# Residual of graph attention: elu plus one in one VectorE call, x added on GpSimd, norm factors ahead of the adj load

## The chip, the cores and the metric

One NeuronCore of a Trainium2 chip runs the whole kernel. The metric is the device time of one execution in microseconds, median of the runs. Engines by their names in the profile: PE is TensorE, DVE is VectorE, ACT is ScalarE, POOL is GpSimd, SP only issues transfers.

## The reference

For 16 batches of 512 tokens with 128 features, a graph attention layer with residual, then a mixture of 8 experts with top 2 routing per batch. Weights, biases and the mean over tokens for the router are left out here.

```python
h = layernorm(x)                              # x: (16, 512, 128)
Wh = h @ W.T
e = leaky_relu((Wh @ a1)[:, :, None] + (Wh @ a2)[:, None, :], 0.2)
attention = softmax(where(adj > 0, e, -9e15))
x = x + elu(attention @ Wh)                   # the residual that is changed
h = layernorm(x)
x = x + layernorm(sum_of_two_experts(h) + h) * gamma + beta
```

## The kernel before

A batch is held as 128 partitions by 4 tiles (T) of 128 columns; the adjacency rows of a batch are 4 tiles of 128x512. Everything is written out engine by engine: each engine has its own program, in order, and semaphores join them (`wait_ge` waits for a count, `then_inc` counts when an instruction ends; `waits_met` is a semaphore count that the engine does by itself after a wait). Each engine's attention loop is a software pipeline: `step(half, n)` does the parts of several batches, and `pipeline` runs the first and the last steps unrolled and those between in a hardware loop over pairs of batches.

What a batch n goes through in the loop:

- VectorE: statistics for the first norm (`stats1`, three steps ahead), the mask -2^53 where adj is zero (`make_mask`, one step ahead, from adj in bf16), per tile the masked row `masked_max`, which adds the mask to the spread destination score in PSUM and takes the row maximum; then per tile the logit, the larger of two shifted copies (`logits`).
- GpSimd: `norms(n + 2)` makes the factors 1/sqrt(variance) of the first norm of batch n + 2 and, in the same calls of 4 or 8 columns, those of the second norm five batches earlier; `row_shifts(n)` makes two shifts per row from the source score and the row maximum (src_alpha, z_max, z_alpha, z_pos, row_max, shift_neg, shift_pos, each 128x4); `load_adj(n + 2)` issues the load of adj, which casts to bf16, on GpSimd's own queue.
- ScalarE: `leaky_part`, the negative branch of the leaky relu, per tile, from shift_neg; `probs`, the exponential per tile; `copy_wh`, which scales the projection by the norm's factors into `whx`; `scale_x2`, the second norm; `exp_h`, the exponential of the attended rows.
- TensorE: transposes, projections, and the attention times Wh (`attend`).

The tail of a batch lies in later steps: in VectorE's step n, `invert_sums` and `normalize` turn the attended sums of batch n - 1 into `h_att`; ScalarE's `exp_h` makes `h_exp = exp(h_att)`; and in VectorE's next step, for batch n - 2, two calls make the residual: `residual_pos` (L730), `x1_part = max(h_att, 0) + x`, and `residual_neg` (L738), `x1_all = min(h_exp, 1) + x1_part`. The sum is x + elu + 1; the second norm removes the one, and the end subtracts it with `beta_less_one`. `stats2` takes the statistics of x1. VectorE's order in a step is: maximum 2 of n, residual_pos, maximum 3, residual_neg, stats2 of n - 2, stats1 of n + 3, mask of n + 1, invert_sums, logits 0, normalize, logits 1 and 2, maxima 0 and 1 of n + 1, logits 3. GpSimd's order is load_adj, norms, row_shifts. Maxima are counted from 0 in the code, so "the third maximum" is tile 2.

## Time and profile before

| | us |
|---|---|
| median of 3 runs (lowest to highest) | 298.63 (297.75 to 301.1) |
| the profiled execution | 300.65 |
| its span, first to last instruction | 298.9 |
| mean granted TensorE clock, share of full speed | 0.978 |
| busy: TensorE, VectorE, ScalarE, GpSimd | 263.3, 241.8, 229.9, 165.4 |

The attention loop takes roughly the first 165 us of the span, the experts the stretch from 190 us on, with the router between them. A busy share is a mean over such stretches; what a change in the loop is worth is read from the loop.

### The profile page before, as it was taken

Reading aid. Unit: us, or ns where it says so; the run is one execution under the profiler, and the core shown is the slowest. Engines: PE = TensorE matmul, PEld = TensorE weight load, DVE = VectorE, ACT = ScalarE, POOL = GpSimd, SP = SyncE. Lnnn points to the kernel's source line nnn. Section 1 sums busy time; section 2 is a strip of 40 time slices with the busy share of each in tenths; the row PEclk is TensorE's granted clock in tenths of the full one; section 3 lists DMA queues with packets and bytes.
Section 4 is the critical chain, followed back from the end, with each engine's and each line's share of the span. In section 5 each row is a group of like instructions: output and inputs, shape, how many; then the busy total and the mean of one; then the engine's idle time right before and its main releaser. Section 6 shows DMA issues by size and latency. Waiting matters only on the chain. (4 is left out here: it accounts for less than half of the span.)

```text
span 298.9 us, 7855 instructions
## 1 busy us (share of the span) xinstructions
PE 263.3 (88%) x1958; PEld 237.2 (79%) x1959; DVE 241.8 (81%) x689; ACT 229.9 (77%) x498; POOL 165.4 (55%) x392
## 2 busy tenths in 40 slices
PE   7696978998889888988897798999999999999990
PEld 5576968897878877978796685689999999999990
DVE  4587899999999999999798976565768787778766
ACT  2366578989989988899788875779779888788670
POOL 3686467686667666876845852114443244432375
PEclk9979799999999999999999899999999999999998
DMA  6999432556367556665301000465464655556313
GB/s 105 174 293 168 66 43 69 98 112 152 71 143 168 113 118 155 140 136 138 83 0 37 35 1 0 164 218 168 142 186 153 201 174 169 175 170 198 107 37 105
DMA packets 47070, 37.26 MB, mean 125 GB/s; under 512 B 2849, under 2 KB 41153, under 8 KB 47041
## 3 DMA queue, kind: packets, MB, share of 16 engines
q1 hardware_dynamic: 38176, 27.49, 29.1%
q0 software_dynamic: 8864, 9.45, 20.4%
q8 instruction: 11, 0.18, 0.3%
q14 instruction: 19, 0.15, 0.1%
HBM read 29.57 MB, written 4.20 MB: 113 GB/s over the span
## 5 line engine op out<-in xcount | busy, mean ns | idle before, releaser
L1450 PE MATMUL banks<-whx,prob_t 128*128 128x129 f32 x512 | 65.6, 277 | 0.0
L1450 PEld LDWEIGHTS banks<-whx,prob_t 128*128 128x128 f32 x512 | 61.7, 194 | 0.0
L1434 PE MATMUL banks<-ident,logit 128*128 128x128 f32 x256 | 40.1, 292 | 19.3 <-DVE logit L701 18.2
L1153 ACT ACTIVATE leaky<-masked_dst,shift_neg 128x512 f32<-128x512 f32 x64 | 44.5, 722 | 8.9 <-POOL shift_neg L512 8.9
L1434 PEld LDWEIGHTS banks<-ident,logit 128*128 128x128 f32 x256 | 29.8, 148 | 26.7 <-DVE logit L701 17.8
L701 DVE SCALAR_TENSOR_TENSOR logit<-masked_dst,shift_pos,leaky 128x512 f32<-128x512 f32 x64 | 47.4, 749 | 4.3 <-ACT leaky L1153 3.8
L1183 ACT ACTIVATE prob_t<-banks 128x512 f32<-128x512 f32 x64 | 36.9, 606 | 11.9 <-PE banks L1434 11.7
L689 DVE CUSTOM_DVE_ANT_0 masked_dst<-mask,banks 128x512 f32<-128x512 bf16 x64 | 42.2, 682 | 2.1 <-PE banks L1411 1.0
L1319 ACT ACTIVATE logit<-logit,nb,rstd 128x128 f32<-128x128 f32 x60 | 24.8, 484 | 15.1 <-POOL nb L611 15.1
L606 POOL TENSOR_SCALAR veps<-mv 128x4 f32<-128x4 f32 x15 | 5.8, 387 | 48.9 <-DVE mv L1020 45.3
L1623 PEld LDWEIGHTS banks<-w2s,masked_dst 128*128 128x128 f32 x256 | 29.8, 192 | 0.6
L1623 PE MATMUL banks<-w2s,masked_dst 128*128 128x128 f32 x256 | 29.9, 275 | 0.0
L1608 PE MATMUL banks<-x2t_hi,w_pair 128*128 128x512 f32 x64 | 26.8, 419 | 0.6 <-issue 0.5
L1623 PEld LDWEIGHTS banks<-w2s,leaky 128*128 128x128 f32 x224 | 26.1, 192 | 0.6
L1623 PE MATMUL banks<-w2s,leaky 128*128 128x128 f32 x224 | 26.2, 275 | 0.0
L484 POOL TENSOR_TENSOR rstd<-sums,minus_half 128x8 f32<-128x8 f32 (+1 forms) x17 | 25.9, 1525 | 0.3
L1002 DVE TENSOR_TENSOR logit<-banks,x_all 128x512 f32<-128x512 f32 x15 | 10.4, 691 | 19.1 <-ACT logit L1319 12.7
L1610 PE MATMUL banks<-x2t_hi,w_pair 128*128 128x512 f32 x64 | 25.3, 395 | 0.0
L1194 ACT ACTIVATE x2s<-x_all,nb,rstd 128x128 f32<-128x128 f32 (+1 forms) x52 | 21.4, 484 | 4.7 <-POOL nb L490 4.6
L1609 PE MATMUL banks<-x2t_lo,w_pair 128*128 128x512 f32 x64 | 24.9, 389 | 0.0
L436 POOL DMA_DIRECT2D adj_sb<-in_adj_dram x16 | 13.8, 861 | 18.6 <-DVE mask L675 17.9
L1411 PE MATMUL banks<-ident,whx 128*128 128x128 f32 x128 | 19.3, 296 | 3.1 <-ACT whx L1144 2.2
(172 smaller groups left out, 577.5 us busy)
## 6 DMA issues: line engine op xcount, KB each, us to landing
adj_sb<-in_adj_dram POOLq DMA_DIRECT2D x16, 512.0 KB, 5.8
w_pair<-w_parts SPq DMA_DIRECT2D x31, 256.0 KB, 2.7
x_all<-in_x_dram SPq DMA_DIRECT2D x16, 256.0 KB, 4.5
w2r<-in_L_ffn_W_dram SPq DMA_DIRECT2D x32, 128.0 KB, 2.1
out_dram<-prob_t SPq DMA_DIRECT2D x15, 256.0 KB, 2.3
x_all<-x2s SPq DMA_DIRECT2D x13, 256.0 KB, 2.3
x_rows<-in_x_dram SPq DMA_DIRECT2D x8, 256.0 KB, 3.1
w_parts<-in_L_ffn_W_dram SPq DMA_DIRECT2D x1, 1024.0 KB, 9.0
```

Of the source, the lines that this page charges most:

```text
L484: nc.gpsimd.tensor_tensor(rstd[:, kinds, :], sums[:, 1, kinds, :], minus_half[:].unsqueeze(1).to_broadcast([P, 2, T])[:, kinds, :], ALU.po ...
L689: nc.vector.tensor_tensor_reduce(out=masked_dst[:, t, :], in0=mask[:, t, :], in1=dst_ps, scale=1.0, scalar=-3e38, op0=ALU.add, op1=ALU.max ...
L701: nc.vector.scalar_tensor_tensor(out=logit[:, t, :], in0=masked_dst[:, t, :], scalar=shift_pos[:, t:t + 1], in1=leaky[:, t, :], op0=ALU.ad ...
L1153: nc.scalar.activation(leaky[:, t, :], masked_dst[:, t, :], ACT.Identity, bias=shift_neg[:, t:t + 1], scale=ALPHA).then_inc(s_leaky, 1)
L1183: nc.scalar.activation(prob_t[:, t, :], lt_ps[t % 2], ACT.Exp).then_inc(s_prob, 1)
L1319: nc.scalar.activation(zn[par][:, tile], zs[par][:, tile], ACT.Identity, bias=nb3[par][:, t:t + 1], scale=rstd3[par][:, t:t + 1]).then_inc ...
L1434: last = nc.tensor.transpose(lt_ps[t % 2][:, c * P:(c + 1) * P], logit[:, t, c * P:(c + 1) * P], ident[:])
L1450: last = nc.tensor.matmul(into[:, 0:D + 1], prob_t[:, t, c * P:(c + 1) * P], whx[par][:, c, 2:WHX], start=(c == 0), stop=(c == T - 1))
L1608: nc.tensor.matmul(hid_ps[kc], lo, x2t_hi[par][:], start=True, stop=False)
L1609: nc.tensor.matmul(hid_ps[kc], hi, x2t_lo[par][:], start=False, stop=False)
L1610: nc.tensor.matmul(hid_ps[kc], hi, x2t_hi[par][:], start=False, stop=True).then_inc(s_hid_ps, 1)
L1623: last = nc.tensor.matmul(y_ps[par][:, t * D:(t + 1) * D], hidden[par][:, kc, t * P:(t + 1) * P], w2s[par][:, kc // FC, kc % FC, :], start ...
```

## The change

- VectorE makes elu plus one in one call, `x1_all = max(min(exp, 1), h_att)`, where it made two calls. For this the attended rows carry one more: `copy_wh` adds 1.0 to whx (so h_att is the old value plus one, since the weights of a row sum to one), and exp_h takes a per-partition bias of -1. The same one in the source and destination scores is taken back in row_shifts by two constants.
- GpSimd adds x to x1_all in a new call, `add_x`, between its factors and its row shifts; it waits for x and for the elu call. That holds for batches 0 to 12; for 13 and 14, whose tails come after the loop, VectorE adds x itself (`add_x_end`), and the last batch keeps its paired calls.
- VectorE's order in a step becomes: elu of n - 2, maxima 2 and 3 of n, stats1, stats2, mask, and then as before.
- GpSimd's order becomes norms, load_adj, add_x, row_shifts; two waits of norms (for ScalarE's last use of the factors' buffers) move down, ahead of the power.
- ScalarE's exp_h moves up by one call, ahead of the third `probs`.

```diff
                     waits_met(pool)
                 nc.gpsimd.dma_start(adj_sb[par][:], adj_dram[b]).then_inc(s_adj[par], 16)
 
+            def add_x(half, n):
+
+                b, h, par = batch_at(half, n)
+                pool.wait_ge(s_x[par], 16 * h + 16)
+                waits_met(pool)
+                pool.wait_ge(s_elu, b + 1)
+                waits_met(pool)
+                nc.gpsimd.tensor_tensor(x1_all[:, b, :], x1_all[:, b, :], x_all[:, b, :], ALU.add).then_inc(s_x1, 1)
+
             def norms(half, n):
 
 
...
                 if past(half, b, 1):
                     pool.wait_ge(s_norm, base)
                 if first:
-                    if past(half, b, 2):
-                        pool.wait_ge(s_wh, T * (b - 1))
                     pool.wait_ge(s_bn1, T * b + T)
                 if second:
                     b2n = b - NORM_LAG
                     if past(half, b2n, 1):
                         pool.wait_ge(s_n2, 3 * b2n)
-                    if past(half, b2n, 2):
-                        pool.wait_ge(s_x2a, (T - V) * (b2n - 1))
                     pool.wait_ge(s_bn2, T * b2n + T)
                 waits_met(pool)
                 nc.gpsimd.tensor_tensor(sums[:, 1, kinds, :], bn[:, kinds, :, 1], bn[:, kinds, :, 4],
...
                     pool.wait_ge(s_n2, 3 * b2n + 1)
                     waits_met(pool)
                     nc.gpsimd.tensor_scalar(nm2[:], nm2[:], -0.5, 0.0, ALU.mult, ALU.add).then_inc(s_n2, 1)
+                if first and past(half, b, 2):
+                    pool.wait_ge(s_wh, T * (b - 1))
+                if second and past(half, b - NORM_LAG, 2):
+                    pool.wait_ge(s_x2a, (T - V) * (b - NORM_LAG - 1))
+                waits_met(pool)
                 pool.wait_ge(s_norm, base + 6)
                 nc.gpsimd.tensor_tensor(rstd[:, kinds, :], sums[:, 1, kinds, :],
                                         minus_half[:].unsqueeze(1).to_broadcast([P, 2, T])[:, kinds, :],
...
                     pool.wait_ge(s_leaky, T * b)
                 pool.wait_ge(s_wh, T * b + T)
                 waits_met(pool)
-                nc.gpsimd.tensor_scalar(src_alpha[:], src, ALPHA, 0.0, ALU.mult, ALU.add).then_inc(s_shift, 1)
+                nc.gpsimd.tensor_scalar(src_alpha[:], src, ALPHA, 2.0 - 2.0 * ALPHA, ALU.mult, ALU.add).then_inc(s_shift, 1)
                 pool.wait_ge(s_md, T * b + T)
                 nc.gpsimd.tensor_tensor(z_max[:], src, dst_max[:], ALU.add).then_inc(s_shift, 1)
                 pool.wait_ge(s_shift, base + 2)
                 waits_met(pool)
                 nc.gpsimd.tensor_scalar(z_alpha[:], z_max[:], ALPHA, 0.0, ALU.mult, ALU.add).then_inc(s_shift, 1)
-                nc.gpsimd.tensor_scalar(z_pos[:], z_max[:], 0.0, 1.0 - ALPHA, ALU.max, ALU.mult).then_inc(s_shift, 1)
+                nc.gpsimd.tensor_scalar(z_pos[:], z_max[:], 2.0, 1.0 - ALPHA, ALU.max, ALU.mult).then_inc(s_shift, 1)
                 pool.wait_ge(s_shift, base + 4)
                 nc.gpsimd.tensor_tensor(row_max[:], z_pos[:], z_alpha[:], ALU.add).then_inc(s_shift, 1)
                 pool.wait_ge(s_shift, base + 5)
...
                 nc.gpsimd.tensor_tensor(rstd2[2][:, u], veps2[:, u], minus_half[:, u], ALU.pow).then_inc(s_n2e, 1)
 
             def step(half, n):
+                if in_range(half, n + 2, KEPT - 1 + NORM_LAG):
+                    norms(half, n + 2)
                 if in_range(half, n + 2) and past(half, n + 2, 2):
                     load_adj(half, n + 2)
-                if in_range(half, n + 2, KEPT - 1 + NORM_LAG):
-                    norms(half, n + 2)
+                if in_range(half, n - 2, KEPT - 1):
+                    add_x(half, n - 2)
                 if in_range(half, n):
                     row_shifts(half, n)
 
...
                 b, h, par = batch_at(half, n)
                 if past(half, b, 1):
                     dve.wait_ge(s_hexp, b)
-                    dve.wait_ge(s_x1, 2 * b - 1)
+                    dve.wait_ge(s_elu, b)
                 dve.wait_ge(s_inv, b + 1)
                 waits_met(dve)
                 nc.vector.tensor_tensor(h_att[:], av_ps[:, :, 0:D], inv_sum[:].unsqueeze(2).to_broadcast([P, T, D]),
                                         ALU.mult).then_inc(s_hatt, T)
 
-            def residual_pos(half, n):
-
-                b, h, par = batch_at(half, n)
-                dve.wait_ge(s_x[par], 16 * h + 16)
-                if past(half, b, 1):
-                    dve.wait_ge(s_x1, 2 * b)
+            def elu_plus_one(half, n):
+
+                b, h, par = batch_at(half, n)
+                dve.wait_ge(s_hexp, b + 1)
                 dve.wait_ge(s_hatt, T * b + T)
                 waits_met(dve)
-                nc.vector.scalar_tensor_tensor(out=x1_part[:], in0=h_att[:].rearrange("p t d -> p (t d)"), scalar=0.0,
-                                               in1=x_all[:, b, :], op0=ALU.max, op1=ALU.add).then_inc(s_x1, 1)
-
-            def residual_neg(half, n):
-                b, h, par = batch_at(half, n)
-                dve.wait_ge(s_hexp, b + 1)
-                dve.wait_ge(s_x1, 2 * b + 1)
-                waits_met(dve)
-                nc.vector.scalar_tensor_tensor(out=x1_all[:, b, :], in0=h_exp[:], scalar=1.0, in1=x1_part[:],
-                                               op0=ALU.min, op1=ALU.add).then_inc(s_x1, 1)
+                nc.vector.scalar_tensor_tensor(out=x1_all[:, b, :], in0=h_exp[:], scalar=1.0,
+                                               in1=h_att[:].rearrange("p t d -> p (t d)"), op0=ALU.min,
+                                               op1=ALU.max).then_inc(s_elu, 1)
+
+            def add_x_end(b):
+                dve.wait_ge(s_x[b % 2], 16 * (b // 2 + 1))
+                dve.wait_ge(s_elu, b + 1)
+                dve.wait_ge(s_x1, b)
+                nc.vector.tensor_tensor(x1_all[:, b, :], x1_all[:, b, :], x_all[:, b, :], ALU.add).then_inc(s_x1, 1)
 
             def stats2(half, n):
                 b, h, par = batch_at(half, n)
-                dve.wait_ge(s_x1, 2 * b + 2)
+                dve.wait_ge(s_x1, b + 1)
                 if past(half, b, 2):
                     dve.wait_ge(s_n2, 3 * (b - 1))
                 waits_met(dve)
...
                                         w1_parts[:, es, 0, :].bitcast(F32), ALU.subtract).then_inc(s_w1lo, 1)
 
             def step(half, n):
+                if in_range(half, n - 2, B - 2):
+                    elu_plus_one(half, n - 2)
                 if in_range(half, n):
                     masked_max(half, n, 2)
-                if in_range(half, n - 2, B - 2):
-                    residual_pos(half, n - 2)
                 if in_range(half, n):
                     masked_max(half, n, 3)
-                if in_range(half, n - 2, B - 2):
-                    residual_neg(half, n - 2)
+                if in_range(half, n + 3):
+                    stats1(half, n + 3)
                 if in_range(half, n - 2, END - 1):
                     stats2(half, n - 2)
-                if in_range(half, n + 3):
-                    stats1(half, n + 3)
                 if in_range(half, n + 1):
                     make_mask(half, n + 1)
                 if in_range(half, n - 1, B - 2):
...
 
             masked_max(0, B - 1, 2)
             masked_max(0, B - 1, 3)
-            residual_pos(0, B - 3)
-            residual_neg(0, B - 3)
+            elu_plus_one(0, B - 3)
+            add_x_end(B - 3)
             moments2_end(B - 3)
             invert_sums(0, B - 2)
             logits(0, B - 1, 0)
             normalize(0, B - 2)
             logits(0, B - 1, 1)
             logits(0, B - 1, 2)
-            residual_pos(0, B - 2)
             logits(0, B - 1, 3)
-            residual_neg(0, B - 2)
+            elu_plus_one(0, B - 2)
+            add_x_end(B - 2)
             invert_tile(0)
             moments2_end(B - 2, invert_tile)
             residual_pos_pair(0)
...
                 act.wait_ge(s_norm, 7 * b + 7)
                 waits_met(act)
                 for t in range(T):
-                    nc.scalar.activation(whx[par][:, t, 0:D + 2], wh_ps[:, t, 0:D + 2], ACT.Copy,
+                    nc.scalar.activation(whx[par][:, t, 0:D + 2], wh_ps[:, t, 0:D + 2], ACT.Copy, bias=1.0,
                                          scale=rstd12[par][:, 0, t:t + 1]).then_inc(s_wh, 1)
 
             def leaky_part(half, n, t):
...
                 b, h, par = batch_at(half, n)
                 act.wait_ge(s_hatt, T * b + T)
                 if past(half, b, 1):
-                    act.wait_ge(s_x1, 2 * b)
-                nc.scalar.activation(h_exp[:], h_att[:].rearrange("p t d -> p (t d)"), ACT.Exp).then_inc(s_hexp, 1)
+                    act.wait_ge(s_elu, b)
+                else:
+                    act.wait_ge(s_dconst, 4)
+                nc.scalar.activation(h_exp[:], h_att[:].rearrange("p t d -> p (t d)"), ACT.Exp,
+                                     bias=minus_one[:]).then_inc(s_hexp, 1)
 
             def last_normalize(t):
                 b = B - 1
                 if t == 0:
                     act.wait_ge(s_hexp, b)
-                    act.wait_ge(s_x1, 2 * b)
+                    act.wait_ge(s_elu, b)
                 act.wait_ge(s_inv, b + t + 1)
-                nc.scalar.activation(h_att[:, t, :], last_av_ps[t][:, 0:D], ACT.Copy,
+                nc.scalar.activation(h_att[:, t, :], last_av_ps[t][:, 0:D], ACT.Copy, bias=-1.0,
                                      scale=inv_sum[:, t:t + 1]).then_inc(s_hatt, 1)
 
             def last_exp(q):
...
                     leaky_part(half, n, 3)
                 if in_range(half, n):
                     probs(half, n, 1)
-                if in_range(half, n):
-                    probs(half, n, 2)
                 if in_range(half, n - 1, B - 2):
                     exp_h(half, n - 1)
+                if in_range(half, n):
+                    probs(half, n, 2)
                 if in_range(half, n):
                     probs(half, n, 3)
 
```

## Rows read from the trace of the kernel before

**Rows 1.** Windows: busy us (instructions) of PE, PEld, DVE, ACT, POOL; granted clock, DMA share, GB/s.

```profile
60.00:80.00 20.00, 17.78 (x146) 16.27 (x147) 19.23 (x52) 17.83 (x42) 14.26 (x37) 1.00 0.56 119
```

**Rows 2.** VectorE's timeline, third maxima: start us, length us, operation.

```profile
35.27 0.68 DVE L689 CUSTOM_DVE_ANT_0 masked_dst<-mask,banks 128x512 f32<-128x512 bf16 x1
...
103.22 0.68 DVE L689 CUSTOM_DVE_ANT_0 masked_dst<-mask,banks 128x512 f32<-128x512 bf16 x1
...
113.40 0.68 DVE L689 CUSTOM_DVE_ANT_0 masked_dst<-mask,banks 128x512 f32<-128x512 bf16 x1
...
122.89 0.68 DVE L689 CUSTOM_DVE_ANT_0 masked_dst<-mask,banks 128x512 f32<-128x512 bf16 x1
...
142.55 0.68 DVE L689 CUSTOM_DVE_ANT_0 masked_dst<-mask,banks 128x512 f32<-128x512 bf16 x1
...
153.13 0.68 DVE L689 CUSTOM_DVE_ANT_0 masked_dst<-mask,banks 128x512 f32<-128x512 bf16 x1
...
163.11 0.68 DVE L689 CUSTOM_DVE_ANT_0 masked_dst<-mask,banks 128x512 f32<-128x512 bf16 x1
```

**Rows 3.** GpSimd's timeline: z_max in a long step.

```profile
105.90 0.20 POOL L504 TENSOR_TENSOR z_max<-whx,dst_max 128x4 f32<-128x4 f32 x1
```

**Rows 4.** Timelines of VectorE, then GpSimd, 154 to 157 us.

```profile
154.34 0.68 DVE L689 CUSTOM_DVE_ANT_0 masked_dst<-mask,banks 128x512 f32<-128x512 bf16 x1
...
154.95 0.69 DVE L738 SCALAR_TENSOR_TENSOR x_all<-h_exp,x_part 128x512 f32<-128x512 f32 x1
...
156.60 0.68 DVE L675 TENSOR_SCALAR mask<-adj_sb 128x2048 bf16<-128x2048 bf16 x1
...
155.11 0.57 POOL L504 TENSOR_TENSOR z_max<-whx,dst_max 128x4 f32<-128x4 f32 x1 [1.48 <-DVE dst_max L689]
...
156.35 0.20 POOL L510 TENSOR_TENSOR row_max<-z_pos,z_alpha 128x4 f32<-128x4 f32 x1
...
156.63 0.70 POOL L512 TENSOR_TENSOR shift_neg<-src_alpha,row_max 128x4 f32<-128x4 f32 x1
```

**Rows 5.** ScalarE's timeline, 157 to 164 us.

```profile
157.36 1.33 ACT L1153 ACTIVATE leaky<-masked_dst,shift_neg 128x512 f32<-128x512 f32 x2 [0.79 <-POOL shift_neg L512]
...
161.88 1.11 ACT L1183 ACTIVATE prob_t<-banks 128x512 f32<-128x512 f32 x2
...
162.83 0.67 ACT L1161 ACTIVATE h_exp<-h_att 128x512 f32<-128x512 f32 x1
```

**Rows 6.** Timelines of GpSimd, then VectorE, around 102.6 us.

```profile
102.52 0.20 POOL L477 TENSOR_TENSOR sums<-sums 128x8 f32<-128x8 f32 x1
...
102.72 0.64 POOL L482 TENSOR_SCALAR nm<-nm 128x4 f32<-128x4 f32 x1
...
102.55 0.75 DVE L701 SCALAR_TENSOR_TENSOR logit<-masked_dst,shift_pos,leaky 128x512 f32<-128x512 f32 x1
```

**Rows 7.** Timelines of GpSimd, then VectorE, 287 to 291 us.

```profile
288.25 0.19 POOL L606 TENSOR_SCALAR veps<-mv 128x4 f32<-128x4 f32 x1 [1.35 <-DVE mv L1020]
...
290.03 1.27 POOL L624 TENSOR_TENSOR prob_t<-logit,gamma_bc 128x512 f32<-128x512 f32 x1
...
287.58 0.38 DVE L1020 BATCH_NORM_AGGREGATE mv<-bn 128x2 f32<-128x6 f32 x4 [0.17 <-DVE bn L1011]
```

**Rows 8.** GpSimd's groups by line and shape: count, busy us, mean ns, idle before.

```profile
L523 POOL TENSOR_SCALAR x_all<-x_all,mv,rstd 128x128 f32<-128x128 f32 x4 | 4.4, 1102 | 0.1
...
L571 POOL TENSOR_SCALAR beta_less_one<-beta_less_one 128x128 f32<-128x128 f32 x1 | 0.3, 302 | 0.1
```

**Rows 9.** VectorE's timeline: four statistics and the mask after them.

```profile
106.75 0.85 DVE L666 BATCH_NORM_STATS2 bn<-x_rows 128x6 f32<-128x128 f32 x4
...
107.52 0.68 DVE L675 TENSOR_SCALAR mask<-adj_sb 128x2048 bf16<-128x2048 bf16 x1
```

**Rows 10.** GpSimd's timeline, then the page's DMA issues (KB each, us to landing).

```profile
99.46 0.87 POOL L436 DMA_DIRECT2D adj_sb<-in_adj_dram  x1 [1.88 <-DVE mask L675]
...
adj_sb<-in_adj_dram POOLq DMA_DIRECT2D x16, 512.0 KB, 5.8
```

More of the change, by code:

```diff
@@ L63, in gat_moe_kernel @@
         minus_half = sb("minus_half", [P, T])
+        minus_one = sb("minus_one", [P, 1])
         gnn_w_sb = sb("gnn_w_sb", [P, D])
@@ L211, in gat_moe_kernel @@
         s_hexp = sem("h_exp_ready")
+        s_elu = sem("elu_plus_one_ready")
         s_x1 = sem("x1_ready")
@@ L332, in keep_x2 @@
                 waits_met(sp)
-                sp.wait_ge(s_x1, 2 * b + 2)
+                sp.wait_ge(s_x1, b + 1)
                 waits_met(sp)
@@ L644, in _ @@
                 nc.vector.memset(whx[i][:], 1.0).then_inc(s_dconst, 1)
+            nc.vector.memset(minus_one[:], -1.0).then_inc(s_dconst, 1)
             dve.wait_ge(s_gw, 48)
@@ L752, in moments2_end @@
                 i = b - KEPT
-                dve.wait_ge(s_x1, 2 * b + 2)
+                dve.wait_ge(s_x1, b + 1)
                 if i > 0:
@@ L855, in residual_neg_pair @@
                 dve.wait_ge(s_hexp, b + q + 1)
-                dve.wait_ge(s_x1, 2 * b + 2 * q + 1)
+                dve.wait_ge(s_x1, b + 2 * q + 1)
                 nc.vector.scalar_tensor_tensor(out=x1_all[:, b, pair], in0=h_exp[:, pair], scalar=1.0,
@@ L861, in moments2_last_pair @@
                 b = B - 1
-                dve.wait_ge(s_x1, 2 * b + 2 * q + 2)
+                dve.wait_ge(s_x1, b + 2 * q + 2)
                 if q == 0:
@@ L1189, in scale_x2 @@
                     act.wait_ge(s_x2k[par], 16 * h)
-                act.wait_ge(s_x1, 2 * b + 2)
+                act.wait_ge(s_x1, b + 1)
                 act.wait_ge(s_n2, 3 * b + 3)
@@ L1229, in step @@
                     probs(half, n, 1)
+                if in_range(half, n - 1, B - 2):
+                    exp_h(half, n - 1)
                 if in_range(half, n):
                     probs(half, n, 2)
-                if in_range(half, n - 1, B - 2):
-                    exp_h(half, n - 1)
                 if in_range(half, n):
@@ L1261, in scale_x2_second_last @@
             def scale_x2_second_last():
-                act.wait_ge(s_x1, 2 * END + 2)
+                act.wait_ge(s_x1, END + 1)
                 act.wait_ge(s_n2e, 6)
```

## The prediction

> **What bounds the kernel now.** I read the windows first [rows 1]: in the attention loop (60 to 80 us) VectorE (DVE) is busy 19.23 of 20 us, TensorE and ScalarE 17.8, GpSimd 14.26, at a granted clock of 1.00. The change touches only this loop, where VectorE is nearly full. Then the timeline of VectorE, a step being from one start of the third maximum to the next [rows 2]: 35.27 to 142.55 us are 11 steps, 107.28 us or 9.75 each; they alternate between 10.18 (103.22 to 113.40) and 9.49 (113.40 to 122.89); the last two, without the statistics of a later batch, take 10.58 and 9.98, 20.56 together.
>
> In a 9.49 step VectorE has hardly a gap. In a 10.18 step the row shifts on GpSimd came late (z_max at 105.90, [rows 3], 2.68 after the step began), so ScalarE's leaky parts were late too. So there are two bounds close together: VectorE's own sum, and a ring: fourth maximum, row shifts on GpSimd, leaky on ScalarE, logits on VectorE, next maxima. The change shortens the first by a call; whether it pays is decided on the ring.
>
> The step from 153.13 to 163.11 shows the ring alone [rows 4]. GpSimd's shift_neg (156.63) started just after VectorE's mask call (156.60) and lasted 0.70 instead of 0.20; it ended with it, at 157.33. ScalarE's leaky, which the logits wait for, began at 157.36 [rows 5]. From the mask's start to the next step's third maximum that is 163.11 - 156.60 = 6.51. The same hold is seen with logits calls: the GpSimd call at 102.52, beside masked maxima and 0.03 before a logits call, took 0.20; the next, inside that call, 0.64 [rows 6].
>
> **The change, part by part.** *The two residual calls become one.* VectorE loses one call of 0.69, some 0.61 of its queue since calls overlap (154.34 to 154.95 holds one call [rows 4]). Its own sum falls from the 9.49 of a gapless step to 8.9.
>
> *x is added on GpSimd.* No 128x512 sum of two SBUF tensors on GpSimd stands in the loop. Nearest is the product at 290.03: 1.27 us, same shape and type [rows 7]. From below, a one-input call of 128 columns took 0.302 [rows 8] against 0.20 for 4 columns [rows 4], 0.63 at 512 if the slope holds; from above, one-input calls of 128 columns beside VectorE's residual and logits calls took 1.10 each [rows 8], so 4.4 for 512. The new call lies beside the masked maxima and the statistics, where a small GpSimd call at 102.52 took its 0.20 [rows 6], so I take 1.27, and keep 0.63 and 4.4 for the range. Per batch this puts 1.27 more on GpSimd; busy 14.26 of 20 is 7.0 of a step of 9.75, so 8.2 of 10 after: it fits, if nothing is held twice.
>
> GPSIMD Engine Reference of the Trainium skill (2.1 Instruction dispatch) gives about 2.5 cycles an element as the two-input floor; at the 1.2 GHz it states that is an estimate of 1.07 us, and with it alone the sum would come to rival A's lower time, since the call would end 0.2 sooner. The row at 290.03 says 1.27, and it decides.
>
> *Where this puts the row shifts.* Let S be the start of the elu call, now ahead of the third maximum. It ends at S+0.69 (the length of the residual call [rows 4]). add_x waits for it, counts a semaphore and starts: with the same order of instructions GpSimd started at 288.25 after a producer that ended at 287.58 + 0.38, so 0.29 later [rows 7]. So add_x runs S+0.98 to S+2.25. Behind it on GpSimd's queue stand the row shifts: src_alpha, then z_max 0.15 to 0.20 later (two calls in a row: 102.52 to 102.72 [rows 6]), at about S+2.4. In the tail step z_max to shift_neg was 156.63 - 155.11 = 1.52, of which 0.37 is the hold on z_max (0.57 for 0.20) [rows 4]; so row_max starts near S+3.3 and shift_neg at S+3.5 to S+3.6.
>
> *Where it puts the mask call.* VectorE: elu, two maxima, each a slot of 0.61, then twice four statistics at 0.77 (106.75 to 107.52 [rows 9]): the mask starts at S+3.4. It was later before, since the second residual call stood in front of the statistics. So shift_neg starts 0.1 to 0.2 after the mask, as in the tail step, and is held to the mask's start + 0.73: S+4.11. leaky starts at S+4.15; before it was at 157.36 - 153.13 = S+4.23 in the tail step. The ring ends 6.51 after the mask: the step is 3.38 + 6.51 = 9.89.
>
> *The exponent now comes just in time.* elu opens the VectorE step and needs h_exp of the step before; the second residual call needed it 1.8 us later. In the tail step leaky began at 157.36 and h_exp ended at 162.83 + 0.67 = 163.50 [rows 5]; moved ahead of one probs call (1.11 for two, 0.95 from start to start of what follows, so 0.48) it ends 5.67 after leaky, S+9.82; with a wait and a counted semaphore (0.17 on VectorE, 0.29 on GpSimd [rows 7]) elu starts at S+10.0 to S+10.1. A per-partition bias may add some hundredths; none of the rows prices it alone. I take 10.0 a step, between 9.89 and 10.1.
>
> *Factors ahead of adj.* The load of adj waited 1.88 us on GpSimd for the mask, then issued in 0.87 [rows 10], with the factors behind it. Now they go first, and end before add_x is wanted: the cause of the late row shifts in the 10.18 steps goes. The load is issued some 4 us later and lands 5.8 later [rows 10]; its mask is a step and a third away, over 8 us of cover; were it gone, VectorE would wait for that part of 5.8. The pow now waits for ScalarE's scaled projection, which is done by then. SP's stores wait for the same x1, ready earlier than before or within 0.2.
>
> *Free edits.* The shifts by one are folded into constants of existing calls (whx, src_alpha, z_pos): nothing. After the loop, the last two x additions stay on VectorE, as many calls as before, in an interval where it waits for TensorE: nothing.
>
> **Sum.** 11 steps x 10.0 = 110.0 against 107.28: +2.7. In the last two the mask comes after one block of statistics, which must wait for add_x: mask near S+3.2, leaky S+4.0, step 4.0 + 5.67 + 0.2 = 9.85; 19.7 against 20.56: -0.85. Together +1.9 on the profiled span of 298.9 (300.65 with what lies around it). That execution is 2.0 above the median of the runs, 298.63; the difference goes on the median: 300.5 us. A measurement of this kernel can tell about 1% from no change, that is 3.0 us, so I expect no change that stands out, on the slow side.
>
> **Rivals.** *A: shift_neg gets in ahead of the mask.* If add_x and its wait are 0.2 shorter, or that hold doesn't apply, shift_neg ends near S+3.4 to S+3.75, leaky starts at S+3.5 to S+3.8 and the step, closed by the exponent, is leaky + 5.67 + 0.2 = 9.4 to 9.65. 11 x 9.5 = 104.5 (-2.8), the last two 19.0 (-1.5): 294.3; with the shorter end of add_x (0.63) 9.3 a step, 292. For it: the margin is only 0.1 to 0.2. Against: the tail step, where 0.03 after the mask was enough.
>
> *B: GpSimd slips a call further.* If add_x lasts over 1.33, row_max too falls inside the mask; it is then held to S+4.1 and shift_neg follows 0.28 later (156.35 to 156.63 [rows 4]), leaky at S+4.45, and the step is 10.3 to 10.4: +6.6 for 11, -0.2 for two: 305. The same follows if the adj issue, which comes right before add_x, is held by the last logits call and the elu call and so starts add_x 0.4 late. For it: GpSimd's free time is just 1.8 of 10 a step. Against: it takes a call dearer than its nearest row, or two holds in a row. At the far bound of 4.4, add_x would end at S+5.4 and the step be near 13, 340 us; the rows at that price lay beside VectorE's residual and logits calls, which add_x meets only if it is late.
>
> *C: VectorE alone bounds.* Then the step would fall to 8.9: 11 x 8.9 = 97.9 (-9.4), the last two -1.5: 288; against it, z_max would have to come at once after the fourth maximum and leaky and the exponent shrink with it, and neither can: 0.04.
>
> **Chances.** Forecast 0.47, A 0.24, B 0.25 (0.02 of it the far bound), C 0.04. The forecast's own range is 298.5 to 302.5 (9.9 to 10.1 a step and 0.5 either way). Faster by over 1% (below 295.6): three quarters of A, and C: 0.22. Slower by over 1% (above 301.6): B and a fifth of the forecast: 0.35. Within: 0.43. The range to 8 in 10 takes A's middle and B's: 293 to 306.
>
> **What would show it.** In the new profile: steps of equal length near 10.0; shift_neg at 0.5 to 0.7 where the mask is, add_x at about 1.27, no idle time of GpSimd on the mask; gaps on VectorE ahead of elu (released by ScalarE's h_exp) and ahead of the first logits. Wrong if shift_neg takes 0.20, if add_x is nearer 1.0 or above 1.4, or if elu never waits.

## The result and the profile after

| us | before | after |
|---|---|---|
| median of 6 runs each (lowest to highest) | 299.26 (297.75 to 301.1) | 303.76 (301.03 to 309.81) |
| ratio, with its 95% interval | 1 | 1.0118 [1.0078, 1.0158] |
| the profiled execution, its span | 300.65, 298.9 | 302.07, 300.3 |
| its mean granted TensorE clock | 0.978 | 0.991 |
| busy: TensorE, VectorE, ScalarE, GpSimd | 263.3, 241.8, 229.9, 165.4 | 260.1, 235.7, 230.8, 181.8 |

The ratio leaves out the disturbed runs, the median of 303.76 does not; by the ratio the change costs 3.5 us of 299.26, from 2.3 to 4.7. The kernel is slower by that, where +1.9 was forecast.

Where the 3.5 us are is read from windows cut at the third maxima: the start, the 11 steps, the last two steps, and all behind the loop. First the kernel before, then the changed one; columns as in [rows 1].

```profile
0.00:35.27 35.27, 27.31 (x179) 23.22 (x180) 23.15 (x66) 17.68 (x35) 21.79 (x58) 0.90 0.86 171
35.27:142.55 107.28, 94.49 (x785) 87.11 (x783) 103.10 (x276) 94.08 (x214) 73.28 (x196) 1.00 0.54 116
142.55:163.11 20.56, 17.32 (x142) 15.60 (x140) 17.60 (x43) 17.61 (x41) 13.61 (x37) 1.00 0.14 38
163.11:298.90 135.79, 124.20 (x857) 111.30 (x858) 97.98 (x308) 100.53 (x210) 56.77 (x103) 0.98 0.42 132
```

```profile
0.00:34.81 34.81, 26.63 (x187) 22.66 (x188) 23.77 (x67) 18.55 (x37) 21.07 (x57) 0.95 0.82 167
34.81:146.39 111.58, 94.33 (x782) 86.75 (x781) 98.28 (x266) 94.48 (x213) 89.09 (x209) 1.00 0.53 111
146.39:165.90 19.51, 16.31 (x136) 14.90 (x135) 15.87 (x40) 17.19 (x40) 13.66 (x37) 1.00 0.26 56
165.90:300.30 134.40, 122.84 (x857) 109.56 (x858) 97.83 (x308) 100.58 (x211) 57.93 (x103) 0.99 0.42 134
```

The 11 steps take 111.58 us, 10.14 each, against 107.28: +4.30. The last two take 19.51 against 20.56: -1.05. The loop is 3.25 longer. The start is 0.46 and the rest behind the loop 1.39 shorter, in stretches whose granted clock is 0.95 against 0.90 and 0.99 against 0.98; the loop is at 1.00 in both. So the profiled spans differ by only 1.4, and the loop itself by about what the ratio says. VectorE's busy time in the 11 steps fell from 103.10 to 98.28, GpSimd's rose from 73.28 to 89.09. VectorE got the time of its call back, and stands idle in it: it is busy 98.28 of 111.58.

Next the page of the changed kernel, the costliest groups: busy, mean ns, idle time of the engine just before.

```profile
L1163 ACT ACTIVATE leaky<-masked_dst,shift_neg 128x512 f32<-128x512 f32 x64 | 44.7, 724 | 18.0 <-POOL shift_neg L524 18.0
L716 DVE SCALAR_TENSOR_TENSOR logit<-masked_dst,shift_pos,leaky 128x512 f32<-128x512 f32 x64 | 47.7, 749 | 9.8 <-ACT leaky L1163 8.3
...
L447 POOL TENSOR_TENSOR x_all<-x_all 128x512 f32<-128x512 f32 (+1 forms) x13 | 16.5, 1272 | 12.0 <-DVE x_all L743 11.9
```

ScalarE now waits 18.0 us for the shifts (8.9 before), and VectorE 8.3 for leaky (3.8 before). The delay goes down the ring: GpSimd, ScalarE, VectorE. add_x takes 1.27, to the hundredth what the product of [rows 7] takes.

A step as forecast, from the timelines of VectorE, GpSimd and ScalarE in the changed kernel:

```profile
44.09 0.69 DVE L743 SCALAR_TENSOR_TENSOR x_all<-h_exp,h_att 128x512 f32<-128x512 f32 x1
...
47.46 0.68 DVE L690 TENSOR_SCALAR mask<-adj_sb 128x2048 bf16<-128x2048 bf16 x1
...
54.16 0.69 DVE L743 SCALAR_TENSOR_TENSOR x_all<-h_exp,h_att 128x512 f32<-128x512 f32 x1
...
44.96 1.27 POOL L447 TENSOR_TENSOR x_all<-x_all 128x512 f32<-128x512 f32 x1 [0.65 <-DVE x_all L743]
...
46.38 0.19 POOL L516 TENSOR_TENSOR z_max<-whx,dst_max 128x4 f32<-128x4 f32 x1
...
47.23 0.20 POOL L522 TENSOR_TENSOR row_max<-z_pos,z_alpha 128x4 f32<-128x4 f32 x1
47.51 0.68 POOL L524 TENSOR_TENSOR shift_neg<-src_alpha,row_max 128x4 f32<-128x4 f32 x1
...
48.22 1.33 ACT L1163 ACTIVATE leaky<-masked_dst,shift_neg 128x512 f32<-128x512 f32 x2 [0.70 <-POOL shift_neg L524]
...
53.22 0.75 ACT L1173 ACTIVATE h_exp<-h_att,minus_one 128x512 f32<-128x512 f32 x1
```

With S = 44.09: add_x S+0.87 to S+2.14, z_max S+2.29, row_max S+3.14, the mask S+3.37, shift_neg S+3.42 and held to 48.19, leaky S+4.13, h_exp until S+9.88, the next elu at S+10.07.

From the sixth step on (counted from the elu at 34.21), where the first statistics begin to wait for the load of x_rows, the steps alternate at first: 9.88 and 10.71, 9.87 and 10.95; the tenth and the eleventh take 9.70 and 9.90. The eighth, a short one, and the ninth, a long one, from the timelines of VectorE, GpSimd and ScalarE in the changed kernel:

```profile
107.81 0.87 DVE L681 BATCH_NORM_STATS2 bn<-x_rows 128x6 f32<-128x128 f32 x4 [0.56 <-DMA x_rows<-in_x_dram]
...
115.22 0.69 DVE L743 SCALAR_TENSOR_TENSOR x_all<-h_exp,h_att 128x512 f32 x1
...
119.27 0.69 DVE L690 TENSOR_SCALAR mask<-adj_sb 128x2048 bf16<-128x2048 bf16 x1
...
108.88 0.20 POOL L524 TENSOR_TENSOR shift_neg<-src_alpha,row_max 128x4 f32<-128x4 f32 x1
...
109.78 0.33 POOL L468 TENSOR_TENSOR sums<-bn 128x8 f32<-128x8 f32 x1 [0.55 <-DVE bn L760]
110.08 0.77 POOL L470 TENSOR_TENSOR sums<-bn 128x8 f32<-128x8 f32 x1
...
112.18 0.76 POOL L481 TENSOR_SCALAR sums<-sums 128x8 f32<-128x8 f32 x1
...
115.38 0.59 POOL L502 TENSOR_TENSOR nb<-nm,rstd 128x4 f32<-128x4 f32 x1 [0.16 <-POOL rstd L496]
116.07 0.85 POOL L438 DMA_DIRECT2D adj_sb<-in_adj_dram  x1
116.94 1.29 POOL L447 TENSOR_TENSOR x_all<-x_all  x1
...
119.49 0.52 POOL L524 TENSOR_TENSOR shift_neg<-src_alpha,row_max 128x4 f32<-128x4 f32 x1
...
120.14 1.33 ACT L1163 ACTIVATE leaky<-masked_dst,shift_neg 128x512 f32<-128x512 f32 x2 [1.67 <-POOL shift_neg L524]
```

In the short step (from 105.35) the first statistics wait 0.56 for x_rows. So the mask comes late, and shift_neg gets in ahead of it (0.20, at 108.88). But the second statistics are late as well, GpSimd's factors wait 0.55 for them, four of the factor calls fall beside VectorE's logits and elu calls and take 0.59 to 0.77 instead of 0.20, and adj's issue starts at 116.07, 0.85 after the next elu. add_x, behind it, runs from S+1.72 (S = 115.22) instead of S+0.87, and leaky starts at S+4.92.

### The profile page after: what moved, and what is told of

Same layout as the page of the kernel before. It is cut to its first block and busy times, and to the rows that moved or that the text cites. A ratio compares the mean times of both kernels' runs of the same rounds, so it can differ in the third digit from the quotient of the medians.

```text
span 300.3 us, 7842 instructions
## 1 busy us (share of the span) xinstructions
PE 260.1 (87%) x1958; PEld 233.9 (78%) x1959; DVE 235.7 (79%) x677; ACT 230.8 (77%) x498; POOL 181.8 (61%) x405
## 5 line engine op out<-in xcount | busy, mean ns | idle before, releaser
L1463 PE MATMUL banks<-whx,prob_t 128*128 128x129 f32 x512 | 64.7, 275 | 0.0
L1463 PEld LDWEIGHTS banks<-whx,prob_t 128*128 128x128 f32 x512 | 60.8, 192 | 0.0
L1447 PE MATMUL banks<-ident,logit 128*128 128x128 f32 x256 | 38.1, 281 | 24.1 <-DVE logit L716 22.8
L1447 PEld LDWEIGHTS banks<-ident,logit 128*128 128x128 f32 x256 | 27.7, 141 | 31.6 <-DVE logit L716 19.8
L1196 ACT ACTIVATE prob_t<-banks 128x512 f32<-128x512 f32 x64 | 38.7, 609 | 8.8 <-PE banks L1447 8.8
L704 DVE CUSTOM_DVE_ANT_0 masked_dst<-mask,banks 128x512 f32<-128x512 bf16 x64 | 41.2, 683 | 1.4 <-DVE logit L716 0.7
L496 POOL TENSOR_TENSOR rstd<-sums,minus_half 128x8 f32<-128x8 f32 (+1 forms) x17 | 24.9, 1464 | 2.5 <-ACT whx L1154 2.1
L1012 DVE TENSOR_TENSOR logit<-banks,x_all 128x512 f32<-128x512 f32 x15 | 10.4, 691 | 19.2 <-ACT logit L1332 11.4
L447 POOL TENSOR_TENSOR x_all<-x_all 128x512 f32<-128x512 f32 (+1 forms) x13 | 16.5, 1272 | 12.0 <-DVE x_all L743 11.9
L1424 PEld LDWEIGHTS banks<-ident,whx 128*128 128x128 f32 x128 | 16.4, 198 | 8.1 <-ACT whx L1154 8.1
```

The lines of the kernel that those rows point to most:

```text
L496: nc.gpsimd.tensor_tensor(rstd[:, kinds, :], sums[:, 1, kinds, :], minus_half[:].unsqueeze(1).to_broadcast([P, 2, T])[:, kinds, :], ALU.po ...
L704: nc.vector.tensor_tensor_reduce(out=masked_dst[:, t, :], in0=mask[:, t, :], in1=dst_ps, scale=1.0, scalar=-3e38, op0=ALU.add, op1=ALU.max ...
L1196: nc.scalar.activation(prob_t[:, t, :], lt_ps[t % 2], ACT.Exp).then_inc(s_prob, 1)
L1424: last = nc.tensor.matmul(dst_ps[:, t * P:(t + 1) * P], whx[par][:, t, 0:1].to_broadcast([P, P]), ident[:], start=True, stop=True)
L1447: last = nc.tensor.transpose(lt_ps[t % 2][:, c * P:(c + 1) * P], logit[:, t, c * P:(c + 1) * P], ident[:])
L1463: last = nc.tensor.matmul(into[:, 0:D + 1], prob_t[:, t, c * P:(c + 1) * P], whx[par][:, c, 2:WHX], start=(c == 0), stop=(c == T - 1))
```

## The experiments

Each ran beside the kernel before. "The period" is the mean of the 11 steps in the profiled execution: 9.75 before, 10.14 in the changed kernel. "After" is the changed kernel.

| run | us | ratio to before, 95% | period |
|---|---|---|---|
| e1_mask_late | 300.91 | 1.0070 [1.0040, 1.0100] | 10.08 |
| e2_add_x_8_columns | 294.22 | 0.9874 [0.9830, 0.9919] | 9.41 |
| e3_exp_early | 301.55 | 1.0083 [1.0039, 1.0127] | 9.89 |
| e4_x_on_vector | 299.80 | 1.0029 [1.0003, 1.0055] | 9.80 |
| e5_before_factors_first | 297.10 | 0.9936 [0.9906, 0.9965] | 9.60 |
| e6_half_x_exp_early | 301.95 | 1.0100 [1.0065, 1.0135] | 9.96 |
| e7_x_on_vector_exp_early | 297.82 | 0.9940 [0.9911, 0.9968] | 9.57 |
| e8_adj_first | 302.91 | 1.0114 [1.0079, 1.0149] | 10.14 |
| e9_adj_last | 301.38 | 1.0052 [1.0022, 1.0083] | 10.00 |
| e10_adj_last_mask_late_exp_early | 298.61 | 0.9979 [0.9953, 1.0004] | 9.85 |
| e11_before_adj_last | 296.68 | 0.9912 [0.9877, 0.9946] | 9.64 |
| e12_x_on_vector_exp_early_adj_last | 297.30 | 0.9935 [0.9905, 0.9965] | 9.70 |

The intervals of e1, e3, e6, e8 and e9 overlap that of the changed kernel (1.0078 to 1.0158). What those orders are worth is read from the steps of one profiled execution each.

**The mask's hold: e1_mask_late.** After, with the mask call moved behind normalize, out of shift_neg's way.

```diff
                 if in_range(half, n - 2, END - 1):
                     stats2(half, n - 2)
-                if in_range(half, n + 1):
-                    make_mask(half, n + 1)
...
                     normalize(half, n - 1)
+                if in_range(half, n + 1):
+                    make_mask(half, n + 1)
```

> The changed kernel with one edit: VectorE's mask call stands behind normalize instead of behind the statistics. Theory (the ring through add_x, row shifts and the mask's hold on shift_neg sets the step): shift_neg takes 0.20 in every step, leaky starts some 0.4 earlier after elu, the step falls from 10.1 to about 9.7, the time by 4 to 5 us to 299. Rival 1 (GpSimd's whole work is the bound, and a hold taken from one of its calls falls on another): the hold moves to the factors, the step stays at 10.1, 303.5. Rival 2 (the exponent on ScalarE comes last in any case): leaky earlier moves the exponent too, so it gives the same 299, but then elu waits for h_exp in every step.

Measured: the period falls by 0.06 only. GpSimd's timeline, a step from the start and a late one:

```profile
47.44 0.20 POOL L524 TENSOR_TENSOR shift_neg<-src_alpha,row_max 128x4 f32<-128x4 f32 x1
...
94.38 0.85 POOL L438 DMA_DIRECT2D adj_sb<-in_adj_dram  x1 [0.48 <-issue]
95.26 1.28 POOL L447 TENSOR_TENSOR x_all<-x_all  x1
```

shift_neg is 0.20 in every step of the loop, and in the first four leaky starts at S+3.64 to S+3.68 instead of S+4.13: the hold is real and keeps leaky back by 0.48. The third and the fourth step are 9.70 and 9.76 long, where after has 10.08 and 10.25. Then adj's issue at 94.38, after an elu at 93.80, starts add_x at S+1.46: steps of about 9.85 and 10.35 take turns, and the gain is lost on GpSimd's queue.

**The size of add_x: e2_add_x_8_columns.** After, with 8 of 512 columns of x added; the rest of x is left out of the residual.

```diff
-                nc.gpsimd.tensor_tensor(x1_all[:, b, :], x1_all[:, b, :], x_all[:, b, :], ALU.add).then_inc(s_x1, 1)
+                nc.gpsimd.tensor_tensor(x1_all[:, b, 0:8], x1_all[:, b, 0:8], x_all[:, b, 0:8], ALU.add).then_inc(s_x1, 1)
```

> The changed kernel with add_x cut to 8 of its 512 columns, so most of x is left out of the residual: the wait and the place of the call stay, its length goes from 1.27 to 0.2. Theory: z_max starts at S+2.0 right behind the fourth maximum, shift_neg is through before the mask starts, the step is 9.4 to 9.5, 12 steps give -8: 295.5. Rival 1 (GpSimd's whole work): its work falls by 1.07 a step, the same sign, 9.1 to 9.4, but then GpSimd has no idle time before add_x. Rival 2 (exponent): elu waits for h_exp in all steps and the step cannot fall below 9.6, 297.

Measured: 294.22 us, the period 9.41. All waits and the order stay; GpSimd's and then ScalarE's timeline show what one size does:

```profile
45.06 0.21 POOL L447 TENSOR_TENSOR x_all<-x_all 128x8 f32<-128x8 f32 x1
46.03 0.20 POOL L516 TENSOR_TENSOR z_max<-whx,dst_max 128x4 f32<-128x4 f32 x1 [0.58 <-DVE dst_max L704]
...
47.17 0.20 POOL L524 TENSOR_TENSOR shift_neg<-src_alpha,row_max 128x4 f32<-128x4 f32 x1
...
47.41 1.34 ACT L1163 ACTIVATE leaky<-masked_dst,shift_neg 128x512 f32<-128x512 f32 x2
```

z_max now waits for the fourth maximum and not for add_x (S+1.99, S = 44.04), shift_neg comes at S+3.13, 0.25 ahead of the mask (47.42), and leaky at S+3.37. Against S+4.13 that is 0.76: 0.30 from z_max and the rest from the hold. The period fell by 0.73. The exponent still ends the step (h_exp is done at 53.16, elu starts at 53.34), 5.93 behind leaky, as after. So add_x's length, ahead of the row shifts, costs the changed kernel 0.73 a step; without it this kernel would beat the one before.

**The exponent last: e3_exp_early.** After, with exp_h ahead of the second probs call instead of behind it.

```diff
-                if in_range(half, n):
-                    probs(half, n, 1)
                 if in_range(half, n - 1, B - 2):
                     exp_h(half, n - 1)
+                if in_range(half, n):
+                    probs(half, n, 1)
```

> The changed kernel with exp_h one probs call earlier on ScalarE (ahead of the second instead of the third). Theory (ring through GpSimd): elu no longer waits, up to 0.1 to 0.3 in some steps, -1 to -2: 302. Rival 2 (exponent is the bound): 0.45 a step, -5: 298.5. Rival 3 (a probs call later delays TensorE's attention): slower, 305.

Measured: period 9.89, 0.25 less. VectorE's timeline, then ScalarE's:

```profile
53.49 0.75 DVE L716 SCALAR_TENSOR_TENSOR logit<-masked_dst,shift_pos,leaky 128x512 f32<-128x512 f32 x1
54.15 0.68 DVE L743 SCALAR_TENSOR_TENSOR x_all<-h_exp,h_att 128x512 f32<-128x512 f32 x1
...
52.94 0.74 ACT L1173 ACTIVATE h_exp<-h_att,minus_one 128x512 f32<-128x512 f32 x1
```

h_exp is done at 53.68, and elu follows the last logits without a gap. So h_exp did end the ring in the changed kernel; the last logits end it some 0.2 sooner: leaky to elu is 5.73 here (48.42 to 54.15) and 5.94 after (48.22 to 54.16).

**x back on VectorE: e4_x_on_vector, e7_x_on_vector_exp_early.** After, with x added by VectorE behind the fourth maximum and no add_x on GpSimd; e7 also has e3's order.

```diff
-                if in_range(half, n - 2, KEPT - 1):
-                    add_x(half, n - 2)          # GpSimd
...
                     masked_max(half, n, 3)
+                if in_range(half, n - 2, KEPT - 1):
+                    add_x_here(half, n - 2)     # the same tensor_tensor on VectorE
```

> The changed kernel with x added by VectorE behind the fourth maximum instead of by GpSimd: elu in one call, the new orders and the factors ahead of adj stay. VectorE has as many calls as the kernel before. Theory: GpSimd's row shifts are prompt, but the sum on VectorE reads two SBUF tensors and holds z_max as the second residual call did; the steps are all near 9.5 to 9.7, since the late factors of the kernel before are gone: 296 to 298, so the move to GpSimd costs 5 to 7 us. Rival (VectorE's queue is what binds, and GpSimd relieves it): as slow as the changed kernel or slower, 304.

> x added by VectorE behind the fourth maximum, as in e4, and exp_h ahead of the second probs call. Theory (with x off GpSimd the step of 9.85 is leaky at S+3.74 and the exponent 6.1 behind it): 5.9 instead of 6.1, 9.6 a step, -2.5 from e4: 297. Rival (VectorE's queue is full at 9.8): no change from e4, 299.8.

Measured: 299.80 and 297.82 us, periods 9.80 and 9.57. In e4, VectorE's and GpSimd's timelines:

```profile
46.69 0.68 DVE L752 TENSOR_TENSOR x_all<-x_all 128x512 f32<-128x512 f32 x1
...
46.85 0.58 POOL L516 TENSOR_TENSOR z_max<-whx,dst_max 128x4 f32<-128x4 f32 x1 [0.43 <-DVE dst_max L702]
```

The sum on VectorE holds z_max, 0.58 instead of 0.20: 0.38 on the ring, against the 0.76 of add_x. e4 missed its 296 to 298: without add_x on GpSimd a step is 0.34 shorter (10.14 to 9.80), since the exponent still ends it, 6.11 behind leaky in the step from 64.56. In e7, with exp_h earlier, elu is 5.74 behind leaky (67.34 to 73.08), and the time came near the 297 expected. e7 makes as many VectorE calls a step as e5, below, and is as fast: with x on VectorE the new form of elu gains nothing that can be measured over the two calls of before, and loses nothing either.

**The order of GpSimd's parts: e5, e8, e9, e11.** e5_before_factors_first is the kernel before with the factors ahead of adj's load and their two late waits; e11_before_adj_last is the same with adj's load behind the row shifts. e8_adj_first is after with adj's load ahead of the factors again; e9_adj_last is after with it behind the row shifts. The order of GpSimd's step in e11:

```diff
-                if in_range(half, n + 2) and past(half, n + 2, 2):
-                    load_adj(half, n + 2)
                 if in_range(half, n + 2, KEPT - 1 + NORM_LAG):
                     norms(half, n + 2)
                 if in_range(half, n):
                     row_shifts(half, n)
+                if in_range(half, n + 2) and past(half, n + 2, 2):
+                    load_adj(half, n + 2)
```

> The kernel before with one part of the change alone: on GpSimd the factors stand ahead of the adj load, and two of their waits move down to the power. Theory (the long steps of the kernel before come from factors that end late, behind the adj load's wait for the mask): no long steps, all near 9.5 to 9.6, 11 steps give -2 to -3: 297. Rival (the adj issue now stands right ahead of the row shifts and is held there by VectorE's logits and residual calls): the row shifts stay late, 299 to 301.

> The changed kernel with one part undone: on GpSimd the adj load stands ahead of the factors again (their two late waits stay). Theory (GpSimd's queue: the adj issue, held by the last logits and the elu call, starts add_x late in some steps): the issue moves to a place where the mask is already made, no add_x starts later than S+1.0, but the factors move back by 0.86 and may start it late in their turn; 302 to 304. Rival (the late factors were the loss of the kernel before): slower by 0.3 a step, 307.

> The changed kernel with the adj load issued behind the row shifts instead of right ahead of add_x. Theory (GpSimd's queue as a ring: statistics of x1, factors, adj issue held by VectorE's calls, add_x, row shifts): add_x starts 0.9 behind elu in every step, none at 1.2 to 1.7, the mask's hold stays: 9.9 to 10.0 a step, -2 to -3 from the changed kernel: 301. Rival (add_x and the mask's hold alone, the adj issue is beside): no change, 303.5.

> The kernel before with the factors first on GpSimd, then the row shifts, then the adj load (e5 had the adj load between). Theory: the row shifts are never late, all steps are VectorE's 9.47 to 9.5: 295.5 to 296.5. Rival (the steps of 9.6 to 9.8 in e5 come from elsewhere): 297, as e5.

Measured: on the kernel before, factors first alone gains 0.64%, and with adj last 0.88%, with intervals that overlap. On the changed kernel, putting adj first again changes nothing (10.14 both): the time came as expected, the way did not. The issue waits for the mask again (0.77, until 109.82 in e8), and the factors behind it start add_x at S+1.33 and S+1.36 in the seventh and the ninth step, where none later than S+1.0 was expected. Adj last gains 0.14 a step. e9's GpSimd timeline, a late step:

```profile
95.89 1.27 POOL L447 TENSOR_TENSOR x_all<-x_all  x1 [0.22 <-DVE x_all L743]
...
98.43 0.20 POOL L524 TENSOR_TENSOR shift_neg<-src_alpha,row_max 128x4 f32<-128x4 f32 x1
99.11 0.86 POOL L438 DMA_DIRECT2D adj_sb<-in_adj_dram  x1 [0.32 <-issue]
```

With the issue out of the way add_x waits for the elu call (94.92) and starts at S+0.86 to S+0.98 in every step, and the seventh and the ninth take 9.88 and 9.89: those two long steps of the changed kernel came from adj's issue ahead of add_x. The fourth and the fifth stay at 10.26 and 10.27. In e11 the 10.18 steps of [rows 2] are gone: behind a first step of 10.50 they are 9.48 to 9.70; in e5, where adj's issue stands ahead of the row shifts, they are 9.47 to 9.80. The window 60 to 80 us of e11, with VectorE busy 19.51 (19.23 in [rows 1], 17.47 after):

```profile
60.00:80.00 20.00, 18.01 (x154) 16.86 (x153) 19.51 (x53) 18.42 (x43) 15.29 (x38) 1.00 0.62 119
```

At 296.68 us e11 beats both kernels; its interval overlaps those of e5, e7 and e12.

**Half of x on each engine: e6_half_x_exp_early.** After, with 256 columns added on GpSimd, 256 on VectorE between the two statistics, and e3's order.

```diff
                     stats1(half, n + 3)
+                if in_range(half, n - 2, KEPT - 1):
+                    add_x_half(half, n - 2)     # columns 2*D to 4*D
                 if in_range(half, n - 2, END - 1):
                     stats2(half, n - 2)
```

> The changed kernel with add_x cut to half of the columns on GpSimd, the other half added by VectorE behind the first norm's statistics, and exp_h ahead of the second probs call. Nothing is left out. Theory (length of add_x ahead of the row shifts, then the mask's hold, then the exponent): add_x ends at S+1.6, z_max is prompt, shift_neg is through before the mask, leaky at S+3.5, the next elu 5.9 later: 9.4 to 9.5 a step, 295 to 296, below both kernels. Rival (VectorE's sum binds with 0.35 more): 9.6 or more, 298.

Measured: 301.95 us, far off the expected time. add_x did fall to 0.74, but from the sixth step on the steps are 10.0 to 10.5 long. VectorE's timeline, then GpSimd's:

```profile
116.64 0.87 DVE L682 BATCH_NORM_STATS2 bn<-x_rows 128x6 f32<-128x128 f32 x4 [0.61 <-DMA x_rows<-in_x_dram]
117.43 0.41 DVE L753 TENSOR_TENSOR x_all<-x_all  x1
118.16 0.87 DVE L770 BATCH_NORM_STATS2 bn<-x_all 128x6 f32 x4 [0.32 <-DVE x_all L753]
...
119.21 0.48 POOL L469 TENSOR_TENSOR sums<-bn 128x8 f32<-128x8 f32 x1 [0.57 <-DVE bn L770]
```

The second statistics come 0.41 of the half sum and 0.32 of its latency later, behind a wait of 0.61 for x_rows; GpSimd's factors wait for them, and adj's issue and add_x stand behind the factors (add_x at S+1.94 at 116.07, S = 114.13). So there is a second ring, on GpSimd: second statistics, factors, adj's issue, add_x, row shifts. Shortening add_x by lengthening that ring gave nothing.

**All orders together: e10, e12.** e10_adj_last_mask_late_exp_early is after with the orders of e1, e3 and e9; e12_x_on_vector_exp_early_adj_last is e7 with adj last.

> The changed kernel with the three orders together: adj load behind the row shifts, mask call behind normalize, exp_h ahead of the second probs call; add_x whole on GpSimd. Theory: shift_neg free (leaky at S+3.65), add_x prompt, elu 5.9 behind leaky: 9.5 to 9.6 a step, 296 to 297. Rival (GpSimd's whole work with the holds binds near 10 however it is ordered): 300 or more.

> e7 (x added by VectorE, exp_h early) with the adj load behind the row shifts. Theory: the few steps of e7 above 9.5 (9.6 to 10.2) go, 296 to 297. Rival: those steps are waits for the rows of x, and stay, 297.8.

Measured: e10 298.61 us, the period 9.85, half of the gain that was expected; no different from the kernel before. Singly the three orders give 0.06, 0.25 and 0.14, together 0.29. VectorE's timeline in e10:

```profile
96.30 0.87 DVE L681 BATCH_NORM_STATS2 bn<-x_rows 128x6 f32<-128x128 f32 x4 [1.21 <-DMA x_rows<-in_x_dram]
...
102.99 0.68 DVE L743 SCALAR_TENSOR_TENSOR x_all<-h_exp,h_att 128x512 f32 x1
```

The wait for x_rows is now 1.21, and from 96.30 to the next elu VectorE has no gap: that wait opens each later step. That the ring through add_x stands close below is worked out, not shown: leaky at 97.03 let the first logits go at about 97.85 (0.81 behind leaky in e3), and they went at 97.94. An earlier load of x_rows wasn't tried. e12 is no different from e7: 297.30 against 297.82, the intervals overlap. Its steps over 9.5 (up to 10.17 and 10.29) did not go, so an issue of adj ahead of the row shifts is not what makes them. What does stays open.

## Why the prediction came out as it did

The side was right, and the forecast about half of what came: +1.9 us against +3.5 [2.3, 4.7] by the ratio. The median of 303.76 lies above the forecast's own range of 298.5 to 302.5 and inside the wide one of 293 to 306. Step by step:

- **Two bounds, the ring deciding: right.** VectorE's saved call became idle time, and the kernel still slowed. Of the kernels with GpSimd's add only e2, which shortens the ring, came below 9.5 a step on the mean, and even its steps (9.1 for the first, 9.30 and more behind it) are not VectorE's 8.9 of rival C.
- **add_x 1.27: right**, 1.26 to 1.29 in all 13 calls; the maxima beside it keep 0.68. The prediction's estimate from the floor in the Trainium skill (GPSIMD Engine Reference, 2.1 Instruction dispatch), 1.07, was 0.2 short. Here its sizes measure 0.20 (8 columns), 0.74 (256) and 1.27 (512), so (1.27 - 0.74) / 256 = 2.07 ns a column, and some 0.2 on top. The Trainium skill's 2.5 cycles (GPSIMD Engine Reference, 2.1 Instruction dispatch), at its 1.2 GHz an estimate of 2.08 ns, agree with the slope.
- **Its place: a little early.** S+0.87 for S+0.98 in the first four steps, since a count reached GpSimd in 0.18 after the elu call and not 0.29. So shift_neg stood 0.05 behind the mask, not 0.1 to 0.2: rival A was nearer than its chance said. The hold applied in the first five steps, ended at S+4.10 (forecast S+4.11), and leaky came at S+4.13 (S+4.15). e1 shows its price, 0.48.
- **The exponent just in time: right in kind, mis-sized.** leaky to elu was taken as 5.87; behind a first step of 5.74 it is 5.94, then 6.03 to 6.11 from the fourth step to the ninth: h_exp takes 0.75 with its bias instead of 0.67, and elu starts 0.18 to 0.36 after it. The longer gaps, 0.28 to 0.36, are those of the elu calls in the hardware loop (74.49 to 126.17), which the prediction's 0.2 left out. e3 shows that it was the end of the ring.
- **Factors ahead of adj: this step failed.** "The cause of the late row shifts in the 10.18 steps goes" holds for the kernel before (e5, e11: a gain), not for the changed one: the issue of adj lands right ahead of add_x and makes it late in two of the eleven steps. That was the second branch of rival B, which the prediction priced at 0.4 late and 10.3 to 10.4 a step; it came with add_x at S+1.22 and S+1.72, 0.35 to 0.85 behind S+0.87, and steps of 10.71 and 10.95, the seventh and the ninth (e9 takes it away). The power's wait, taken as met, was not always: in three steps it waited 0.50 to 0.51 for ScalarE's scaled projection, but add_x behind it still waited 0.94 for elu, so no cost shows.
- **A wait that the prediction did not have.** It priced the mask's new place, but not that of the first statistics, which the change also moves up: they now wait up to 0.6 for x_rows (none before). In the eighth step the load was issued at 104.63, 3.2 ahead of the statistics at 107.81; in the kernel before one was issued at 102.92, 3.8 ahead of those at 106.75. The wait sets the mask later, which freed shift_neg in the sixth, eighth, tenth and eleventh step (0.20, the prediction's own sign of being wrong), and sets the factors later, which fed the late issue. The freed steps are still 9.70 to 9.90, not rival A's 9.4 to 9.65. What the wait costs by itself was not tried.
- **Steps of equal length near 10.0: wrong in form, nearly right in mean.** First 9.88 to 10.27, then 9.70 to 10.95, mean 10.14. +4.30 instead of +2.7 is the term that was mis-sized. The last two steps, 19.51 against a forecast of 19.7, were right by luck: they took 10.24 and 9.28 where 9.85 each was forecast.
- **Idle time of GpSimd on the mask, gaps ahead of elu and the first logits: as forecast.** GpSimd waited 17.9 us in 11 waits for the mask before adj's issue, and has no such wait among its longest now; the page shows 8.3 us on leaky, and VectorE's waits from 60 to 140 us hold 0.9 on h_exp.
- **Chances.** Slower by over 1% had 0.35, no change 0.43; the ratio of 1.0118 with a lower end of 1.0078 doesn't settle between them, though slower at all is settled.

## What to carry to other kernels

Before work is moved to an engine with free time, see what stands behind it in that engine's queue: 1.27 us on GpSimd, busy 68% of the steps, cost more than 0.69 on a VectorE busy 96% of them, since the row shifts that ScalarE, and through it VectorE, waits for were queued behind it (10.14 a step against 9.80 in e4). A call taken off the busiest engine pays only if that engine's own sum is the longest ring; here the rings through add_x, the exponent and, in the long steps, the factors were each longer. When an order changes, every call that moves up has to be held against the load that it reads, and parts of a change are worth timing alone: the one part that helped (factors first on GpSimd, e5) was hidden under the part that lost.

## What the hardware showed that was not expected

- A small GpSimd call that starts inside some VectorE calls lasts until that call ends: 0.52 to 0.78 instead of 0.20 beside logits, the mask (bf16 from SBUF) and a sum of two SBUF tensors (z_max in e4), and 0.33 where it starts late in the mask (109.78). In the seventh step shift_neg started 0.05 ahead of the mask (98.41 and 98.46) and was held too, 0.78. But beside the masked maxima, one operand of which is in PSUM [rows 6], and beside the statistics (z_max at 46.38) such a call keeps its 0.19 to 0.20. The Trainium skill names contention with VectorE instructions that have two SBUF inputs or run in a 2-port mode (GPSIMD Engine Reference, 1. Specifications); the rows of calls with two SBUF operands agree, while the mode in which the mask ran stands in no row. The price here is the rest of the other call.
- The same wait took longer in the hardware loop than in the unrolled steps: elu started 0.28 to 0.36 after h_exp ended in the loop and 0.18 to 0.19 outside, and add_x 0.29 to 0.31 after elu and 0.18 to 0.20 outside, where it waited for nothing else. What in the loop costs this is not shown.
- add_x, beside the maxima and the statistics, was not lengthened (1.26 to 1.29), nor were the maxima (0.68).
- ScalarE's exponential over 128x512 went from 0.67 to 0.75 with a per-partition bias; the bias alone, in its old place, was not tried.
